# Cross-attention queries copied with a factor of -1/8 and minima in place of maxima, and a shorter softplus correction, in a two-layer decoder on one core

### What does this kernel compute?

```python
# state-space mixer
dt = jax.nn.softplus(dt @ dt_proj_w.T + dt_proj_b)
dA = jnp.exp(jnp.einsum('bld,dn->bldn', dt, A))
u = jnp.einsum('bld,bln->bldn', x, Bc) * dt[..., None]
...
h_flat = _dyadic_scan(u_flat, decay)
...
# cross-attention
scale = d ** (-0.5)
scores = jnp.einsum('bhid,bhjd->bhij', q, k) * scale
attn = jax.nn.softmax(scores, axis=-1)
out = jnp.einsum('bhij,bhjd->bhid', attn, v)
return out @ Wo + bo
```

### What does the change do?

The queries are copied out of PSUM with the factor -1/8, so the scores arrive scaled and with their sign turned; the minimum over a row is then already the bias of the exponential, which takes the scores with the scale -1.0, and the small product on DVE (L1459) is gone. In the step sizes the factor `soft_r` is no longer built (L1520) nor multiplied in (L1523), and the correction is subtracted. Step counts follow.

```diff
-HEAD_STEPS, TAIL_STEPS, CROSS_STEPS = 47, 5, 22
+HEAD_STEPS, TAIL_STEPS, CROSS_STEPS = 45, 5, 6
...
-            def late(k, dst, bank):
+            def late(k, dst, bank, scale=None):
...
-                nc.scalar.copy(dst, bank).then_inc(late_out, 1)
+                if scale is None:
+                    nc.scalar.copy(dst, bank).then_inc(late_out, 1)
+                else:
+                    a_(dst, bank, ACT.Copy, scale=scale).then_inc(late_out, 1)
...
-                        last = a_(pexp[u % 2][:, b, :], at.score[u % 2][:, b * S:(b + 1) * S], ACT.Exp, bias=nm[:, u % 4, b:b + 1], scale=SCALE,
+                        last = a_(pexp[u % 2][:, b, :], at.score[u % 2][:, b * S:(b + 1) * S], ACT.Exp, bias=nm[:, u % 4, b:b + 1], scale=-1.0,
...
-                    late(routed + 6 + k, qT[:, k, :], late_banks[(6 + k) % 4])
+                    late(routed + 6 + k, qT[:, k, :], late_banks[(6 + k) % 4], -SCALE)
...
-                    step.after(v.tensor_reduce(mx[:, u % 4, :], at.score[u % 2][:, :].rearrange("p (b j) -> p b j", b=2), AX, ALU.max))
-                    v.tensor_scalar(nm[:, u % 4, :], mx[:, u % 4, :], -SCALE, None, ALU.mult).then_inc(nm_ready, 1)
+                    v.tensor_reduce(nm[:, u % 4, :], at.score[u % 2][:, :].rearrange("p (b j) -> p b j", b=2), AX, ALU.min).then_inc(nm_ready, 1)
...
-                step.after(v.tensor_scalar(soft_r, soft_e, 0.5, -1.0, ALU.mult, ALU.add))
                 dve.wait_ge(soft_u_ready, 2 * n + 2)
                 step.after(v.scalar_tensor_tensor(soft_e, soft_d, 1.0, soft_e, ALU.subtract, ALU.subtract))
-                step.after(v.tensor_tensor(soft_e, soft_e, soft_r, ALU.mult))
                 dve.wait_ge(relu_ready, IC * n + IC)
-                step.after(v.tensor_tensor(dt, dt, soft_e, ALU.add))
+                step.after(v.tensor_tensor(dt, dt, soft_e, ALU.subtract))
```

More of the change, by code:

```diff
@@ L307, in decoder @@
     xpad = arena[:, units_at:units_at + IC * 2 * (S + KCONV - 1)].rearrange("p (c s t) -> p c s t", c=IC, s=2)
-    soft_e, soft_l, soft_d, soft_r = chunks_at(units_at), chunks_at(units_at + IC * W), dtx, chunks_at(late + 2 * NG * W)
+    soft_e, soft_l, soft_d = chunks_at(units_at), chunks_at(units_at + IC * W), dtx
     qT, kT, vv = a(QC, W), a(QC, W), a(TT, QI)
-    mx, nm, sm = a(4, 2), a(4, 2), a(TT, QH)
+    nm, sm = a(4, 2), a(TT, QH)
     pexp, pT = [a(2, S) for _ in range(2)], [a(4, P) for _ in range(2)]
```

### Where does the old version spend its time?

How to read it: one execution, slowest core, us unless ns; L and a number is a source line. 1 busy time by engine, 2 the same in 40 slices (tenths; PEclk the granted TensorE clock), 3 DMA queues, 4 the chain that set the end, 5 groups by cost and what they waited for, 6 DMA issues and landing times. The chain is left out here.

```text
span 2439.1 us, 33598 instructions
## 1 busy us (share of the span) xinstructions
PE 2070.7 (85%) x12304; PEld 1268.9 (52%) x12304; DVE 1749.3 (72%) x2604; ACT 1053.5 (43%) x1646; POOL 291.1 (12%) x332
## 2 busy tenths in 40 slices
PE   4999999999999999884669778988798888669994
PEld 3666666666666666541224444444444445546662
DVE  6677777777777788769999989989899984210002
ACT  1222222222222222338666876576758842212220
POOL 1111111111111111100000000010010001310005
PEclk8999999999999999997869888978799996769997
DMA  6000000000000100011111110111101102103333
GB/s 235 2 1 18 27 26 1 18 27 26 1 18 27 31 1 1 1 56 41 52 41 36 42 52 24 37 41 35 35 24 54 52 18 78 44 20 108 108 116 112
DMA packets 57485, 102.79 MB, mean 42 GB/s; under 512 B 7828, under 2 KB 39087, under 8 KB 56832
## 3 DMA queue, kind: packets, MB, share of 16 engines
q1 hardware_dynamic: 54272, 93.67, 11.6%
q0 software_dynamic: 3072, 7.28, 1.0%
HBM read 87.10 MB, written 14.94 MB: 42 GB/s over the span
## 5 line engine op out<-in xcount | busy, mean ns | idle before, releaser
L1983 PE MATMUL pa<-arena 128*128 128x512 f32 x512 | 303.1, 722 | 93.4 <-DVE arena L1499 93.1
L1491 DVE TENSOR_TENSOR_SCAN arena<-arena 128x1024 f32<-128x1024 f32 x128 | 292.3, 2284 | 9.4 <-ACT arena L885 9.0
L1713 PE MATMUL po<-arena 128*128 128x256 f32 x960 | 224.2, 385 | 0.0
L1983 PEld LDWEIGHTS pa<-arena 128*128 128x128 f32 x512 | 102.7, 220 | 227.2 <-DVE arena L1499 125.8
L1703 PE MATMUL pa<-arena 128*128 128x512 f32 x480 | 212.4, 594 | 4.0 <-ACT arena L705 3.7
L553 POOL TENSOR_SCALAR arena<-arena 128x2 f32<-128x2 f32 (+1 forms) x92 | 27.7, 301 | 1513.9 <-DVE arena L1355 835.5
L1171 DVE TENSOR_TENSOR arena<-pa,arena 128x512 f32<-128x512 f32 x256 | 158.6, 681 | 67.3 <-PE pa L1661 67.2
L727 ACT COPY arena<-pa 128x512 f32<-128x512 f32 x128 | 65.7, 600 | 324.9 <-PE pa L1661 324.9
L869 ACT ACTIVATE arena<-arena 128x510 f32<-128x510 f32 x256 | 170.5, 717 | 59.4 <-DVE arena L1491 51.3
L1713 PEld LDWEIGHTS po<-arena 128*128 128x128 f32 x960 | 176.8, 189 | 32.8 <-issue 6.0
L1618 DVE TENSOR_TENSOR arena<-po,arena 128x512 f32<-128x512 f32 x16 | 11.1, 692 | 243.3 <-PE po L2252 217.5
(11 more groups left out here) (255 smaller groups left out, 3685.8 us busy)
## 6 DMA issues: line engine op xcount, KB each, us to landing
arena<-bc_rows SPq DMA_DIRECT2D x64, 512.0 KB, 4.4
arena<-in_L_ffn_W SPq DMA_DIRECT2D x16, 1024.0 KB, 7.3
arena<-in_L_attn_W SPq DMA_DIRECT2D x8, 1024.0 KB, 5.5
rows_to_experts<-arena SPq DMA_DIRECT2D x4, 1024.0 KB, 12.7
arena<-rows_to_experts SPq DMA_DIRECT2D x8, 512.0 KB, 8.8
rows_from_experts<-arena SPq DMA_DIRECT2D x8, 512.0 KB, 3.3
arena<-in_x SPq DMA_DIRECT2D x4, 512.0 KB, 7.6
arena<-in_rows SPq DMA_DIRECT2D x8, 256.0 KB, 3.1
```

Source lines behind the costliest of these rows:

```text
L1491: v.tensor_tensor_scan(h.rearrange(flat), decay.rearrange(flat), h.rearrange(flat), 0.0, ALU.mult, ALU.add).then_inc(scan_done, 1)
L1713: last = mm(po[s][:, ts(i, D)], gT[:, c, ts(tile, P)], w2[:, c, :], start=c == 0, stop=c == FM - 1)
L1983: last = mm(pa[c][:, :], ident, uh[i % len(uh)][:, n, :], start=g == 0 and n == 0, stop=g == NS // NG - 1 and n == NG - 1)
```

### What were the times without the change?

| | |
|---|---|
| median of 3 runs | 2440.91 us (2438.87 to 2442.47) |
| span of the profiled execution | 2439.1 us |
| busy PE / DVE / ACT / POOL | 2070.7 / 1749.3 / 1053.5 / 291.1 us |
| stage of mixer 1, 1337 to 1512 us: DVE / ACT / PE busy | 161.66 / 131.62 / 138.22 of 175 us |
| stage with the last cross-attention alone, 2020 to 2130 us: DVE / ACT / PE busy | 35.18 / 31.16 / 88.84 of 110 us |
| DVE scans | 128, 2284 ns each |

### Faster or slower?

About level: a run takes 0.42% less time than it did.

| | before | whole change |
|---|---|---|
| median of the timed runs | 2443.11 us (10 runs) | 2432.78 us (2424.05 to 2438.92, 10 runs) |
| ratio, 95% interval | | 0.9958 [0.9947, 0.9969] |
| span of the profiled execution | 2439.1 us | 2432.4 us |
| the same kernels, in a later session | 2440.85 us (20 runs) | 2433.01 us, ratio 0.9966 [0.995, 0.9983] |

The kernel is 0.42% faster, about 10 us.

The account below looks back on a forecast made before the run. DVE was taken to set the pace in the mixer stages, as long as ACT's decays keep up. Gains of 7.5 + 1 + 4.5 - 0.3 = 12.7 us gave 2428 us, range 2420 to 2436.

Parts of the forecast that it names:

- Each removed product saves 0.18 us: Between scan units in the mixer stages: 48 of 64 small DVE products go, 8.8 us, 7.5 counted after PE and ACT waits.
- The 16 products of the last cross-attention: Last cross-attention, running alone: ACT waits on this product 11 times, at most 11 x 0.2 = 2.2 us; 1 us counted.
- The softplus gives 4.5 us of the 14 removed: Step sizes of four pairs: 3.5 us less DVE each; first counts 3.5, two between 0.5 each, last nothing.
- The queries' copies cost 0.3 us: Queries' copies become activations with a scale: 0.1 us for each of the last copies, 0.3 us cost in all.
- The strongest way to no change: ACT and PE pace the units, lower clock in the PE-heavy end takes the rest: 2439 us; within 0.2% given 0.09.

### Why was the prediction right in direction and size, and where its steps missed?

**The main cause.** The kernel got about 10 us faster (2443.11 to 2432.78 us, ratio 0.9958, interval 0.9947 to 0.9969) for two reasons of about equal size. DVE paces the scan units beside which the cross-attention runs, and 48 small products with their waits left it: with those 48 alone removed the kernel was 4.9 us faster (ratio 0.998, interval 0.9972 to 0.9989). And DVE builds the step sizes with two instructions less, which let the first mixer start 3.0 us earlier: the shorter softplus correction alone gave 4.4 us (ratio 0.9982, 0.9973 to 0.9991). Both together, 9.3 us, are the result within its interval (7.6 to 12.9 us).

**The forecast.** 2428 us in a range of 2420 to 2436 was forecast, as 12.7 us of gain. Direction and range hold; the gain was 10.3 us. Its terms:

- *Each removed product saves 0.18 us, so 8.8 us for 48, of which 7.5 were counted.* (48 x 0.18 is 8.6.) The saving per product was right (0.77 to 0.58 us from the reduction's start to the next product's start). In the trace with only these 48 removed, the last scan started 11.3 us earlier than in the trace of before (a lead of 11.3 us), of which 48 x 0.19 = 9.1 us are the products; the rest I put down to stretches in which the trace of before had less clock for PE, which no run isolates. But the time was only 4.9 us shorter; in the trace 4.0 us of the lead went in the last stage (96.75 us at a granted clock of 0.65, against 92.77 at 0.69), which has as many instructions as before. The term was too big by 2.6 us, and what it left out is a stage that comes after the saving and whose length goes with PE's clock.
- *The 16 products of the last cross-attention, which runs alone, give 1 us.* This step failed. With those 16 alone removed the kernel took 1.0007 of the time before (0.9997 to 1.0018), 1.7 us more if anything. The reasoning priced the shorter chain from DVE over ACT to PE, and put a change of PE's clock there at nothing. The chain did get shorter, by 0.21 us a round trip, and at one granted clock, 0.65, the stage took 95.75 us without the 16 products and 96.75 and 96.78 us with them, the 1 us of the forecast. But the clock did not stay. Against the kernel before (92.77 us at 0.69) the stage with only these 16 removed, and the queries' copies in the new form, was 3.0 us longer. And two kernels alike within 0.13 us at every scan of the mixers, one with the 16 products and one without, took 96.75 us at 0.65 and 102.63 us at 0.58 for this stage. How much of that the average execution shows is open: the traces with and without products differ by 6.2 us in the mean, the timed ratios by 2.2 us at the most. Why the clock falls for longer after a start 0.7 us earlier is not shown either.
- *The softplus gives 4.5 us of the 14 removed: 3.5 for the first pair, 0.5 for each of the two pairs between, nothing for the last.* Measured 4.4 us with this part alone (2.2 to 6.6 by the interval). The first pair gave 3.0 us, as DVE now waits a little for ACT's exponentials (0.56 and 0.25 us). The rest was right in kind: at each later entry the first scan came 2 to 4 us earlier and the second gave about 3 us back, with waits for ACT of 3.09 us at the first of these entries and 5.45 us at the last, where they had been 0 and 2.73. That the total meets the forecast so closely is partly luck: over the three later entries the lead, as the second scan shows it, changed by +0.1, +0.9 and -0.8 us, so the trace does not show where the 1.4 us beyond the first pair come from. The decays of the second unit stand behind the late copies on ACT, and those behind PE; DVE is not in that chain.
- *The queries' copies cost 0.3 us, 0.1 for each of the last ones.* No row of the kernel before stood behind that figure. A copy as an activation with a scale takes 0.60 us, the plain one 0.59. The term is nothing.

**Where the gain of the whole change went.** It led by 15.8 us at the last scan, kept 15.0 us to the first score of the last stage, and 5.1 us to its end; the stages behind it gave 1.5 us back, for 6.7 us in the profiled execution. The 325 matmuls of the last stage took 89.36 us of PE, against 75.04. The strongest way to no change that the prediction named was a slightly lower granted clock in the PE-heavy end; that way was real (102.66 us at 0.58 against 92.77 at 0.69 in the last stage), and took about two thirds of the lead in this execution, but not all.

**Luck on the other side.** Some of the lead is the same effect in favour: as the mixer of the third pair began, the trace of before had a granted clock of 0.65 (1581 to 1615 us), the one after 0.94 (1570 to 1602 us), and the lead there rose from 6.04 to 12.95 us in three scans, for which only two removed products (0.4 us) stand. The same kernel traced a second time had 9.40 us of lead at the scan where the first had 6.04. So a lead in one trace is not the gain; the timed ratio of each part is.

The Trainium skill (TensorE: Matmul & The Clock Gate, Part 1) has two states of PE's clock, 1.2 and 2.4 GHz, and says that the point of the switch differs from run to run of one kernel. The traces agree with the two levels (the same eight matmuls take 1.97 or 1.10 us). The timed runs of the changed kernel spread over 15 us (2424.05 to 2438.92), but no run isolates what of that is the clock's.

### What carries over to other kernels?

Cost a removed instruction in three questions: does its engine pace the stage (here yes, 0.19 us each), does the next wait belong to that engine's chain (at the later entries it did not: of 14 us removed 4.4 reached the time), and does a later stage hang on something that is not work at all, such as PE's granted clock. Shortening a chain on which PE waits may buy nothing: look at the granted clock of that stage in both traces before believing the sum. When leads of single traces disagree with the times, run each part alone and add up the timed ratios.

### What did the runs show of the hardware?

- A DVE product of 128x2 elements is busy for 0.17 us; with its wait for the reduction ahead of it, it takes 0.19 us of DVE's time. A 128x2048 product of two f32 operands takes 2.29 us. The Trainium skill (VectorE: DVE Perf Modes, the section on the TRN2 errata) gives 2291 ns for an f32 tensor_tensor add of 2048 elements; the trace agrees, with 2292 ns.
- Two traces that agreed within 0.13 us at every scan of the mixers, up to 1977 us, differed by 5.9 us in the length of the last stage of some 100 us, after PE reached one group of matmuls 0.71 us earlier in one of them. The granted clock of that stage was 0.58, 0.65 or 0.69 to 0.70, and its length 102.6 to 102.7, 95.8 to 96.8 or 92.8 us with it, in all eight traces.
- The granted clock of a stage can change though its work does not: in the two traces without the 48 products beside the mixers, and with the last stage's 16 kept, that stage had the same 325 matmuls and 101 DVE instructions as before and took 96.75 and 96.78 us at 0.65, where it took 92.77 us at 0.69.
